# Folding the two width halves on GpSimd ahead of the column transform

### What is the reference?

```python
x1 = x + attn_out + ms                      # windows of 8x8; ms: 3x3 convolution, relu, 1x1
h = gelu(layernorm(x1) @ fc1_w.T + fc1_b)   # per pixel
out = x1 + h @ fc2_w.T + fc2_b
...
x_ht = dht_2d(out)                          # Hartley transform over height and width
out_ht[:, :, :20, :20] = compl_mul2d(x_ht[:, :, :20, :20], w1)
y = gaussian_smoothing_4d(dht_2d(out_ht) / (H * W))
return y * (abs(fftfreq(W)) <= 0.25)
```

### What does the change do?

Since cos and sin of the column angle repeat, with alternating sign, half a width later, the even components depend only on the sum of both halves and the odd ones only on the difference. GpSimd now forms sum and difference of x1t (tile x1f) and of act_h (tile act_f), four operations on 128 x 1024 float32 per strip, behind its window copies. TensorE's width transform becomes, for each bank, four products with 32 columns each (x1f and act_f, even and odd) on the four column groups of the array, without accumulation. ScalarE applies the second gelu right behind the first instead of at the start of the next strip, and stores the components with four transfers a strip instead of two.

```diff
     colb = np.concatenate([np.cos(ang), np.sin(ang)], 1).reshape(2, 128, COMP).transpose(1, 0, 2)
-    colb = np.pad(colb, [(0, 0), (0, 0), (0, 64 - COMP)])
+    colb = np.stack([colb[:, 0, 0::2], colb[:, 0, 1::2]], 1)
+    colb = np.pad(colb, [(0, 0), (0, 0), (0, 32 - M)])
...
+            def folded(dst, src, done):
+                for k, op in ((0, ALU.add), (1, ALU.subtract)):
+                    pool.tensor_tensor(dst[:, k], src[:, 0], src[:, 1], op).then_inc(done[k], 1)
+
+            def folded_x1(par, c1, c2):
+                pool.wait_ge(t_ok[1][1], c1)
+                if c2 is not None:
+                    pool.wait_ge(z_ps[1], c2)
+                folded(x1f, x1t[par], x1f_ok)
+
+            def folded_hidden(c1):
+                pool.wait_ge(f_ok[0], c1)
+                pool.wait_ge(f_ok[1], c1)
+                folded(act_f, act_h, actf_ok)
...
                     for j in range(CH):
                         windows(1 - par, j)
+                if since >= 1:
+                    folded_x1(1 - par, c1, c2 if since >= 2 else None)
+                    folded_hidden(c1)
...
                 for part in range(2):
-                    sc.dma_start(zv[n, part], zs[64 * part:64 * part + COMP].rearrange(
-                        "k g (r c) -> k (g r) c", r=4)).then_inc(z_out, 16)
+                    for odd in range(2):
+                        q = 64 * part + 32 * odd
+                        sc.dma_start(zv[n, part, odd:COMP:2], zs[q:q + M].rearrange(
+                            "k g (r c) -> k (g r) c", r=4)).then_inc(z_out, 16)
...
-                if since >= 2:
-                    gelu(1, c2)
                 scores_in(2, c0)
...
                 if since >= 1:
                     gelu(0, c1)
+                    gelu(1, c1)
                 token_major(0, par, c0)
...
             def scaled(q, c1, c2):
                 if q == 0 and c2 is not None:
-                    v.wait_ge(z_ps[1], c2)
+                    v.wait_ge(actf_ok[1], c2)
...
-            def components(r, par):
-
-                for e in range(2):
-                    for part, src in ((0, x1t[par]), (1, act_h)):
-                        last = mm(bank[B_Z[r]][64 * part:64 * part + 64, :], colb[:, e, :],
-                                  src[:, e, 4 * r:4 * r + 4, :], e == 0, e == 1)
+            def components(r):
+
+                for part, src in ((0, x1f), (1, act_f)):
+                    for odd in range(2):
+                        q = 64 * part + 32 * odd
+                        last = mm(bank[B_Z[r]][q:q + 32, :], colb[:, odd, :], src[:, odd, 4 * r:4 * r + 4, :])
                 last.then_inc(z_ps[r], 1)
...
                 if since >= 2:
-                    for q in range(2):
-                        p.wait_ge(f_ok[q], c2)
-                    components(0, par)
-                    components(1, par)
+                    for k in range(2):
+                        p.wait_ge(x1f_ok[k], c2)
+                        p.wait_ge(actf_ok[k], c2)
+                    components(0)
+                    components(1)
```

More of the change, by code:

```diff
@@ L347, in main @@
         x1t = [sb(f"x1t{i}", [128, 2, WS, 128]) for i in range(2)]
+        x1f = sb("x1f", [128, 2, WS, 128])
+        act_f = sb("act_f", [128, 2, WS, 128])
         act_h = sb("act_h", [128, 2, WS, 128])
@@ L355, in main @@
         minus_half = sb("minus_half", [128, WS, 2])
-        colb = sb("colb", [128, 2, 64])
+        colb = sb("colb", [128, 2, 32])
         zs = sb("zs", [128, 2, BANK])
@@ L391, in main @@
         f_ps, f_ok, h2_ok = sems("f_ps", 2), sems("f_ok", 2), sems("h2_ok", 2)
+        x1f_ok, actf_ok = sems("x1f_ok", 2), sems("actf_ok", 2)
         z_ps, z_ok, z_out = sems("z_ps", 2), sems("z_ok", 2), sem("z_out")
@@ L514, in windows @@
                     .then_inc(xw_ok[j], 1)
+            def folded(dst, src, done):
[10 more added lines that the diff above has]
+                folded(act_f, act_h, actf_ok)
             def strip(n1, par, s, following, since=2, until=2):
-                _, c1, c0, cn = counts(pool, n1)
+                c2, c1, c0, cn = counts(pool, n1)
                 if since >= 1:
@@ L536, in drain @@
                 inverse_deviation(1, n1 - 1)
+                folded_x1(1, n1 - 1, n1 - 2)
+                folded_hidden(n1 - 1)
             pool.memset(minus_half[:], -0.5).then_inc(half_set, 1)
@@ L593, in columns @@
                 if r == 0:
-                    sc.wait_ge(z_out, c2 * 32 if isinstance(c2, int) else sc.snap(c2 * 32))
+                    sc.wait_ge(z_out, c2 * 64 if isinstance(c2, int) else sc.snap(c2 * 64))
                 sc.activation(zs[:, r, :], bank[B_Z[r]][:], ACT.Identity).then_inc(z_ok[r], 1)
@@ L645, in drain @@
             def drain(n1):
-                gelu(1, n1 - 2)
                 columns(0, n1 - 2)
@@ L654, in drain @@
                 store(n1 - 1)
-            sc.sem_inc(z_out, 32)
+            sc.sem_inc(z_out, 64)
             scores_in(0, 1)
@@ L659, in _ @@
             all_strips(sc, strip, turn, drain)
-            sc.wait_ge(z_out, 32 * (ALL + 1))
+            sc.wait_ge(z_out, 64 * (ALL + 1))
         @block.vector
@@ L971, in drain @@
                     p.wait_ge(t_ok[1][a], n1 - 1)
[L972 to L975, removed]
+                for k in range(2):
+                    p.wait_ge(x1f_ok[k], n1 - 2)
+                    p.wait_ge(actf_ok[k], n1 - 2)
+                components(0)
+                components(1)
                 for r in range(2):
@@ L980, in drain @@
                 for q in range(2):
-                    p.wait_ge(f_ok[q], n1 - 1)
-                components(0, 1)
-                components(1, 1)
+                    p.wait_ge(h2_ok[q], n1 - 1)
+                for k in range(2):
+                    p.wait_ge(x1f_ok[k], n1 - 1)
+                    p.wait_ge(actf_ok[k], n1 - 1)
+                components(0)
+                components(1)
             p.wait_ge(consts_in, 16)
```

### What did one profiled run look like?

How to read it: one execution, slowest core, us unless ns; L and a number is a source line. 1 busy time by engine, 2 the same in 40 slices (tenths; PEclk the granted TensorE clock), 3 DMA queues, 4 the chain that set the end, 5 groups by cost and what they waited for, 6 DMA issues and landing times. The chain is left out here.

```text
span 4836.6 us, 224558 instructions
## 1 busy us (share of the span) xinstructions
PE 4342.4 (90%) x98530; PEld 2602.7 (54%) x98530; DVE 3108.9 (64%) x12792; ACT 2741.4 (57%) x4580; POOL 1580.4 (33%) x1335
## 2 busy tenths in 40 slices
PE   0899999999999999989999999999999999457998
PEld 0555555555555555555555555555555555226766
DVE  0576776777767676767676767777777777226433
ACT  4566666666666566656566656656566555102444
POOL 2333333333333333434333333333333434000000
PEclk9999999999999999999999999999999999666999
DMA  8222222222222222222222222211111111673999
GB/s 282 98 92 90 92 92 82 85 91 92 92 90 92 73 92 92 92 78 94 83 92 90 94 90 76 89 58 58 58 58 58 58 55 50 204 268 99 340 340 336
DMA packets 286095, 549.54 MB, mean 114 GB/s; under 512 B 14864, under 2 KB 229296, under 8 KB 270448
## 3 DMA queue, kind: packets, MB, share of 16 engines
q1 hardware_dynamic: 198608, 480.00, 28.3%
q10 hardware_dynamic: 84768, 55.06, 4.6%
q0 software_dynamic: 1792, 0.52, 0.2%
HBM read 358.30 MB, written 176.16 MB: 111 GB/s over the span
## 5 line engine op out<-in xcount | busy, mean ns | idle before, releaser
L504 POOL TENSOR_TENSOR rstd<-vare,minus_half 128x16 f32<-128x16 f32 x256 | 742.3, 2900 | 2145.0 <-DVE vare L703 2145.0
L778 PE MATMUL bank<-xt,conv_w 64*32 64x512 f32 (+1 forms) x18432 | 1112.5, 594 | 4.3 <-issue 3.2
L712 DVE SCALAR_TENSOR_TENSOR act_h<-bank,rstd,ffn_b 128x64 f32<-128x64 f32 x4096 | 797.5, 274 | 7.3 <-PE bank L778 5.8
L721 DVE SCALAR_TENSOR_TENSOR x<-bank,x_b,xt 128x512 f32<-128x512 f32 x512 | 350.7, 744 | 659.5 <-PE bank L778 659.5
L571 ACT ACTIVATE hid<-bank,conv_b 128x512 f32<-128x512 f32 x256 | 161.9, 684 | 919.5 <-PE bank L778 919.5
L690 DVE BATCH_NORM_STATS2 stats<-x1t 128x6 f32<-128x64 f32 x4096 | 543.9, 211 | 185.1 <-ACT x1t L584 106.3
L508 POOL TENSOR_TENSOR prob<-prob,rden 128x512 f32<-128x512 f32 x512 | 517.9, 1043 | 316.3 <-DVE rden L683 316.3
L778 PEld LDWEIGHTS bank<-xt,conv_w 64*32 64x32 f32 x18432 | 380.6, 105 | 414.5 <-issue 375.7
L778 PE MATMUL bank<-xw,g_w 128*128 128x512 f32 x1024 | 550.3, 641 | 22.9 <-POOL xw L512 17.5
L667 DVE TENSOR_REDUCE mx<-bank 128x8 f32<-128x512 f32 x512 | 329.6, 685 | 267.6 <-PE bank L778 267.4
L778 PE MATMUL bank<-x1t,colb 128*64 128x512 f32 x1024 | 470.8, 603 | 6.7 <-ACT act_h L589 6.7
(11 more groups left out here) (142 smaller groups left out, 6205.8 us busy)
## 6 DMA issues: line engine op xcount, KB each, us to landing
xt<-in_x SPq DMA_DIRECT2D x240, 640.0 KB, 5.0
out<-stage SPq DMA_DIRECT2D x256, 512.0 KB, 8.0
xg<-in_x SPq DMA_DIRECT2D x96, 1024.0 KB, 8.3
mode_columns<-zs ACTq DMA_DIRECT2D x256, 160.0 KB
work<-mode_columns SPq DMA_DIRECT2D x40, 1024.0 KB, 10.8
xs<-in_x SPq DMA_DIRECT2D x8, 4096.0 KB, 20.2
w<-in_w ACTq DMA_DIRECT2D x2, 6400.0 KB, 54.3
xt<-in_x SPq DMA_DIRECT2D x8, 1152.0 KB, 5.5
```

The costliest lines, as they stand in the source:

```text
L504: pool.tensor_tensor(rstd[:, q], vare[:, q], minus_half[:], ALU.pow).then_inc(rstd_ok[q], 1)
L712: last = v.scalar_tensor_tensor(out=act_h[:, q, h, a * C:a * C + C], in0=bank[B_F[q][a]][:, h * C:h * C + C], scalar=rstd[:, q, h, a:a + 1 ...
L721: last = v.scalar_tensor_tensor(out=x1[:, :, at], in0=bank[B_A[q][k]][:].rearrange("c (h w) -> c h w", h=WS), scalar=x1_b[:], in1=xt[par][ ...
L778: return p.matmul(o, l, r, start=start, stop=stop, skip_group_check=True)
```

### How long did it take before?

| what | before |
|---|---|
| measured, median of 3 | 4834.49 us |
| the profiled execution, its own time | 4838.45 us |
| its span in the trace | 4836.6 us |
| TensorE matmul busy | 4342.4 us (90%) |
| VectorE busy | 3108.9 us (64%) |
| ScalarE busy | 2741.4 us (57%) |
| GpSimd busy | 1580.4 us (33%) |
| granted TensorE clock, mean | 0.963 |

### What was expected?

TensorE was taken to bound the main stage: about 1.7 us saved a strip, about 215 us over 128 strips, less some 5 us of longer drain, gave 4628 us, between 4600 and 4695 us, with chance 0.92 of faster by over 0.2%.

### Faster or slower?

New time over old: 0.9839, so faster.

The changed kernel takes 4756.65 us (median of 4 runs, 4746.75 to 4760.93) against 4834.19 us for the kernel before in runs on the same chip: a ratio of 0.9839, 95% interval 0.982 to 0.9857. It is faster by about 78 us, little more than a third of the 206 us that were forecast; the time lies above the range.

What follows compares the result with a forecast made beforehand.

Steps and rivals of the forecast that it cites:

- The product itself: TensorE's width transform: eight steps of two products become four of four, 3.58 us becomes about 1.8 us a strip.
- The step that failed: TensorE in the main stage: about 1.7 us a strip, about 215 us over 128 strips, nearly all shortens the end.
- four folds: GpSimd, each strip: four operations on 1024 elements take about 8 us, in time for the products, slack some 2 us.
- The rivals: From the experiments: GpSimd's folds or their VectorE lock-out, or the two extra stores, eat the gain; no chance given.
- The drain: Behind the last strip: some 5 us longer, as its folds lie bare.
- The way to the other side: Folds at half speed or slowing VectorE: act_h's sums 4 us late, near 4900 us; slower by over 0.2%: chance 0.06.
- VectorE's lock-out: Main stage: GpSimd's folds slow VectorE by contention, one way for act_h's sums to come 4 us late, near 4900 us.

### Why was the prediction wrong?

The direction and the saving in the product itself were right; that the saving reaches the end was not. Faster by 206 us to 4628 us was forecast, faster by 78 us to 4756.65 us was measured.

- **The product itself.** Said: eight steps of two overlapping products become four steps of four, 3.58 us a strip becomes about 1.8 us. Right: the mean is 1.85 us, so 1.73 us a strip and 221 us over 128 strips left TensorE's program.
- **The step that failed.** Said: nearly all of that lies on the path that sets the end, because TensorE runs nearly without a gap. TensorE's time was taken as the sum of its products, and the supply of its instructions stood in that sum at nothing. In 91 strips of the first three image pairs the component products gave 1.73 us a strip and the other groups grew by 1.24 us, 0.87 us of it in the two groups of small products right behind them (second half of the scores, then of the values). Idle time of TensorE that the profile puts down to "issue", that is, to no wait it shows, rose inside the loop turns of the main stage from 38.0 us in 63 stops to 113.8 us in 176.
- **The main cause.** TensorE runs out of instructions. They come in packets of 16,384 bytes, 256 instructions; packets seldom start closer than 3.4 us to each other, and the groups of small products use 256 up in about 2.2 us. TensorE stops at the seams between packets: in one loop turn of eight strips all 14 such stops lay at 82 or 83 modulo 256 instructions. The component products are 32 instructions, before and after; for 3.58 us they let the supply catch up, for 1.85 us they no longer do. The change shortened the very stretch that hid the supply.
- **What shows it.** With the four folds left out, TensorE's program has as many instructions as before the change and its seams lie at the same places; only the products are shorter. That kernel stopped 168 times inside the turns, 111.1 us, against 63 times and 38.0 us. With 448 of some 1,480 instructions a strip taken from the value projections and the feed-forward, the change brings 117 us instead of 78; with 672 taken, the scores' too, 168 us. In the smaller cut the strips of the first and the last image pair went from 29.1 to 27.55 and 27.40 us, while those of the two middle pairs, where a seam falls right behind the component products in nearly every strip, stayed at 29.1 us; in the larger cut these went from 28.95 to 27.64 us too. The rivals fell: without any fold on GpSimd the changed kernel took 4740.9 us, and with two stores a strip instead of four 4752.55 us, both with nearly the same stops (184.4 and 181.2 us of "issue" from 400 to 4000 us, against 186.3 us with both).
- **GpSimd.** Said: four folds take about 8 us, and that of act_h ends about 2 us before the products need it. One fold of 1024 elements took 2.36 to 2.37 us, so four take 9.4 us, and in one strip followed through the trace act_h's sums were there 1.5 us ahead. No wait for GpSimd's folds arose in the loops. All GpSimd work together is worth at most the 16 us by which the kernel without folds is shorter, and the ranges of these runs overlap.
- **The drain.** Said: 5 us longer. Behind the last strip TensorE waited 14.0 us for the folds, where it had waited 6.7 us for the gelu: 7 us more, near what was said. From the last strip's relu to the end of the last component product it took 33.2 us instead of 32.5 us, partly because the products there are shorter too.
- **The way to the other side.** A late fold that makes the products wait did not happen. A form of VectorE's lock-out did: the small difference of means on VectorE rose from 180 ns to 757 ns on average, and in one strip it began at 1990.44 us, while GpSimd folded, and ended at 1991.92 us, 0.04 us after the fold. It was off the path: no wait of TensorE for VectorE grew by more than 3 us.
- **What stays open.** Why a packet begins late after a seam is passed (4.3 us in one case) was not tried; loads of the next strip in the same transfer engines are one possibility, only argued here. Of the 142 us between 221 us and the 79.5 us that the main stage lost, 76 us are seen as more stops inside the turns. With the slower issue around the seams counted in, it is more: the time of the instructions around each of 633 seams over their usual time grew by 85 to 115 us, an estimate from the two traces that depends on how many instructions are counted in. That leaves some 27 to 57 us without an account.

### What carries over to other kernels?

An engine that is busy nearly all the time can be bound by the supply of its instructions and not by its work: compare how many instructions each stretch issues for its time, and look for idle time in the middle of a group that no semaphore can explain. Shortening a long product with few instructions takes away slack that dense groups beside it live on, so price such a change together with its neighbours. If the stops lie a multiple of 256 instructions apart, fewer and larger instructions in the dense groups can be worth more than shorter products: here 144 us against 78, though with results in another order, which the rest of the kernel would have to take up.

### What did the runs show of the hardware?

- The same strip code, in two loops of one kernel, gained 1.6 to 1.7 us or nothing, by where the seams of 256 instructions fell (29.1 us a strip became 27.55 and 27.40 us in the loops of the first and the last image pair, and stayed at 29.1 us in the loop between).
- Right behind the branch that starts a loop turn TensorE stood still twice: in one turn of eight strips 2.9 and 4.6 us after the change, 3.0 and 4.5 us before it. Over the main stage 22 such stops came to 72 us in either kernel.
- After a packet of instructions had landed, TensorE went on about 1.4 us later: over the 217 stops of the changed kernel's main stage that are put down to "issue", the time since the last landing had a median of 1.41 us, a 5th percentile of 1.23 us and a 95th of 1.77 us.
- Four 128 x 32 products overlapped as well as two of 128 x 64: 1.85 us for four steps is 0.46 us a step, against 0.45 us a step in eight steps of two.
- A VectorE operation on two operands in SBUF stood until GpSimd's fold ended (1.48 us in one strip, against 0.18 us on average before), while the reductions and normalisation moments beside it kept their times (685 and 680 ns, 211 and 211 ns). The Trainium skill, page "SBUF — State Buffer", section "SBUF: two separate sides", says that a VectorE operation with two SBUF inputs and a GpSimd operation that reads SBUF take the same pair of ports for a whole instruction, and that the other one waits; the trace agrees.
